# First layer norm left unscaled until the sampled q, the copies of qT and the exponential; softmax by tiles of 128 pixels

## The chip, the cores and the metric

One Trainium2 chip runs the same program on eight cores, one image of the batch on each. The cores exchange nothing. The metric is the device time in microseconds of the slowest core. A profiled execution gives a span (first to last instruction) for every core, and the trace shown here is that of the slowest one, core 5 unless another is named.

The engines are named as the profile names them: PE is the matrix engine (PEld its weight loads), DVE the vector engine, ACT the scalar engine, POOL the GpSimd engine, SP the engine that issues most transfers.

## The reference

For each image x of 128 channels and 16 x 16 pixels (256 tokens of 128 channels):

```python
x = x + conv0(ln_c(x))                  # deformable attention
t = tokens(x); t = t + ffn0(ln_t(t))    # 8 experts, top 2, each 128 -> 512 -> 128 with gelu
x = image(t); x = x + conv1(ln_c(x))    # channel attention from max and mean
t = tokens(x); t = t + ffn1(ln_t(t))    # 8 experts, top 2

# conv0, ln_c(v) = (v - mean) / sqrt(var + eps) over the channels of a token
q = w_q @ x
t = gelu(q[..., ::4, ::4] * w_off1 + b_off1)      # 16 sampled positions
off = tanh(w_off2 @ t) * 4.0                      # per group of 16 channels
kv = w_kv @ grid_sample_bilinear(q, positions + off)
sim = (q * scale).T @ k                           # per head: 256 pixels x 16 positions
out = w_out @ (v @ softmax(sim).T) + b_out
```

## The kernel before, in words

Every engine has its own program, written out by hand in `attention()`, `experts(0)`, `channels()` and `experts(1)`; semaphores are the only order between engines, and each engine takes its instructions strictly in the written order.

`attention()` is a chain of small operations. The 256 tokens lie as two tiles of 128 (t = 0, 1), tokens on the partitions in `xt_in` and `xn`. `statistics(m, src)` on DVE does a BN_STATS and a BN_AGGR per tile into `mv` (mean, variance); `root(m)` on POOL raises the variance to the power -0.5 into `rstd`; `normalise(m)` then makes `xn`: tile 0 on DVE (subtract and scale), tile 1 on DVE (centred) and ACT (scaled). PE turns both tiles into channels on partitions (`turned`), ACT copies the 16 sampled columns (`xn_s`) and all 256 (`xn_c`, which lies in the buffer `acc`). Then come q at the samples (`pB`), gelu (`tg`), the masked `tm`, the offsets `th`, the distances `dist` and bilinear factors `smp`, the samples `kvf` (through `qT`, q with pixels on partitions), keys and values (`kbd`, `vbd`), the scores in `pC`, the softmax in `att` and its transpose `attT`, and the new x in `x1t`, on which the second layer norm (m = 1) works. Its result turned and rounded is `xh`, its remainder `xl`.

An expert stage (`experts(n)`) multiplies in three products of 128 x 256: high times high, low times high, high times low. The weights come as raw f32 (`raw`, six slots of one expert); `wh` is the rounded high part, made by ACT for experts 0 to 4 (`weights_hi`) and by a casting transfer from POOL for the rest; `wl`, the low part, is made by DVE or POOL (`weights_lo`), a half expert (a piece) at a time. A slot of `raw` is loaded again only after both its pieces are in `wl`. The tables `HI_PIECES`, `LO_PIECES`, `POOL_CASTS` and `POOL_LO` say how many pieces are made at which named point. DVE makes pieces 0, 1, 2, 4, 5, in this order; PE needs piece 0 for its first unit, piece 2 for its third, and POOL's piece 3 for its sixth.

`keep_clock(n)` issues n products of 512 columns whose result nobody reads; `KEEP` says how many stand where. In `experts`, DVE reads the gate logits (`choose`), makes the remainder `hl` of each unit of hidden values (`split`), and `comb`, the shares of the experts, for which POOL waits before it makes its pieces 6 and later.

## Time and profile before

| what | us |
|---|---|
| median of 3 runs | 86.74 (86.54 to 87.0) |
| the profiled execution: its time | 86.62 |
| its span on the slowest core, core 5 | 84.8 |
| spans of cores 0 to 7 | 84.4, 84.1, 84.5, 84.4, 84.5, 84.8, 84.7, 84.3 |
| busy on core 5: PE, DVE, ACT, POOL | 77.3, 60.3, 59.0, 53.4 |

The profiled execution took 1.82 us more than its longest span. Busy PE time holds the filler products of `keep_clock` (62 of them, 18.3 us), so the 91% of the page does not say that PE had useful work all the time. Start times are counted from the span's start on each core.

### The profile page before, as it was taken

To read this page: it belongs to the slowest core of one execution; us is meant where nothing else is said; L and a number is where in the kernel's file an instruction comes from. 1 tells how busy PE (TensorE), PEld (TensorE's weight loads), DVE (VectorE), ACT (ScalarE), POOL (GpSimd) and SP (SyncE) were. 2 spreads that over 40 slices of the span, in tenths; PEclk is the share of its full clock that TensorE was granted. 3 is DMA by queue.
4 is the path that set the end of the run, shared out by engine and by line. 5 is a ranking of instruction groups with operands and counts; after the bars stand their busy time and mean duration, and the time that the engine had idled before them with its cause. 6 is when DMAs were issued, how large, how long until landed. Compare 5 with 4: busy or idle time off the path is not lost.

```text
span 84.8 us, 1677 instructions; the slowest of 8 cores (84.1 to 84.8 us)
## 1 busy us (share of the span) xinstructions
PE 77.3 (91%) x544; PEld 63.4 (75%) x544; DVE 60.3 (71%) x173; ACT 59.0 (70%) x139; POOL 53.4 (63%) x61
## 2 busy tenths in 40 slices
PE   5998988989999999999999979789999999999940
PEld 2333636454899999999999634529999999999930
DVE  1252488877887735669998736538798997999880
ACT  4215697793799999999899123734987995886700
POOL 1030050658978989999968098595019999998300
PEclk9999999999999999999999999999999999999999
DMA  1369999998999999999999782430000174000001
GB/s 27 108 174 216 309 309 336 305 276 288 263 288 301 290 332 307 315 365 354 313 346 267 259 340 87 99 149 8 0 0 4 36 184 163 0 0 0 0 0 62
DMA packets 4920, 15.86 MB, mean 187 GB/s; under 512 B 552, under 2 KB 1200, under 8 KB 4912
## 3 DMA queue, kind: packets, MB, share of 16 engines
q1 hardware_dynamic: 3040, 9.58, 37.1%
q0 software_dynamic: 1584, 5.77, 23.7%
q10 hardware_dynamic: 288, 0.41, 1.8%
q8 instruction: 4, 0.07, 0.3%
q14 instruction: 4, 0.03, 0.2%
HBM read 15.62 MB, written 0.14 MB: 186 GB/s over the span
## 4 chain that ended last, share of the span: by engine, by line
PE 43%; POOL 26%; issue 18%; DVE 8%; ACT 1%; POOLq 0%; DVEq 0%; ACTq 0%
POOL wl L974 14%; PE pH L338 8%; POOL wh L979 7%; PE pY L508 5%; PE pY L504 4%; PE pY L505 4%; PE pH L445 4%; PE pH L446 4%; PE pH L447 4%; POOL rstd L984 3%; POOL acc L999 2%; DVE xn L742 1%; PE pA L361 1%; PE pH L387 1%; PE pH L372 1%
## 5 line engine op out<-in xcount | busy, mean ns | idle before, releaser
L974 POOL TENSOR_TENSOR wl<-raw,wh 128x512 fp32r<-128x512 f32 x27 | 34.2, 1288 | 9.7 <-DVE comb L898 4.8
L664 ACT ACTIVATE pH<-pH,par 128x256 f32<-128x256 f32 x60 | 24.1, 450 | 3.8 <-PE pH L447 2.1
L910 DVE TENSOR_TENSOR hl<-pH,hh 128x512 fp32r<-128x512 f32 x30 | 20.4, 689 | 5.2 <-ACT hh L673 4.8
L338 PE MATMUL pH<-idle 128*128 128x512 bf16 x62 | 18.3, 432 | 0.9 <-DVE idle L953 0.9
L504 PE MATMUL pY<-hh,wh 128*128 128x256 f32 x64 | 18.3, 287 | 0.0
L508 PE MATMUL pY<-hl,wh 128*128 128x256 f32 x64 | 18.1, 283 | 0.0
L505 PE MATMUL pY<-hh,wl 128*128 128x256 f32 x64 | 17.8, 279 | 0.0
L445 PE MATMUL pH<-xh,wh 128*128 128x256 f32 x56 | 16.0, 286 | 0.0
L446 PE MATMUL pH<-xh,wl 128*128 128x256 f32 x56 | 15.8, 283 | 0.0
L447 PE MATMUL pH<-xl,wh 128*128 128x256 f32 x56 | 15.8, 282 | 0.0
L673 ACT ACTIVATE hh<-pH 128x512 fp32r<-128x512 f32 x19 | 11.4, 600 | 1.6
L338 PEld LDWEIGHTS pH<-idle 128*128 128x128 bf16 x62 | 6.8, 113 | 7.4 <-issue 2.8
L505 PEld LDWEIGHTS pY<-hh,wl 128*128 128x128 f32 x64 | 12.1, 190 | 0.0
L504 PEld LDWEIGHTS pY<-hh,wh 128*128 128x128 f32 x64 | 12.1, 189 | 0.0
L508 PEld LDWEIGHTS pY<-hl,wh 128*128 128x128 f32 x64 | 12.0, 187 | 0.0
L447 PEld LDWEIGHTS pH<-xl,wh 128*128 128x128 f32 x56 | 10.7, 190 | 0.0
L446 PEld LDWEIGHTS pH<-xh,wl 128*128 128x128 f32 x56 | 10.7, 190 | 0.0
L445 PEld LDWEIGHTS pH<-xh,wh 128*128 128x128 f32 x56 | 10.6, 189 | 0.0
L999 POOL TENSOR_TENSOR acc<-acc,prod 128x256 f32<-128x256 f32 x10 | 7.4, 737 | 1.8 <-DVE prod L924 1.6
L908 DVE CAST hh<-pH 128x512 fp32r<-128x512 f32 x11 | 7.5, 683 | 0.8 <-ACT pH L664 0.7
L984 POOL TENSOR_TENSOR rstd<-mv,half 128x2 f32<-128x2 f32 x4 | 2.9, 716 | 8.1 <-DVE mv L735 8.1
L924 DVE SCALAR_TENSOR_TENSOR prod<-pY,par,cb 128x256 f32<-128x256 f32 x15 | 7.2, 477 | 0.7 <-issue 0.6
(212 smaller groups left out, 112.1 us busy)
## 6 DMA issues: line engine op xcount, KB each, us to landing
raw<-in_weights SPq DMA_DIRECT2D x16, 512.0 KB, 8.7
wh<-in_weights POOLq DMA_DIRECT2D x11, 512.0 KB, 15.4
cb<-comb_rows SPq DMA_DIRECT2D x2, 384.0 KB, 5.2
par<-in_params ACTq DMA_DIRECT2D x1, 249.5 KB, 6.7
par<-in_params ACTq DMA_DIRECT2D x1, 152.0 KB, 3.0
xt_in<-in_xt SPq DMA_DIRECT2D x1, 128.0 KB, 2.8
x_c<-in_x SPq DMA_DIRECT2D x1, 128.0 KB, 6.6
out<-x_moe SPq DMA_DIRECT2D x1, 128.0 KB, 1.8
```

Source lines behind the costliest of these rows:

```text
L338: mm(pH[1][:], idle[:].to_broadcast([P, P]), idle[:].to_broadcast([P, 4 * P]), start=True, stop=True)
L445: mm(bank, hi, mh, start=first, stop=False)
L446: mm(bank, lo, mh, start=False, stop=False)
L447: return mm(bank, hi, ml, start=False, stop=last)
L504: mm(y, hi, ring(hh, K)[:, part], start=j == 0, stop=False)
L505: mm(y, lo, ring(hh, K)[:, part], start=False, stop=False)
L508: last = mm(y, hi, ring(hl, K)[:, part], start=False, stop=j == J - 1)
L664: last = fn(one, one, ACT.Gelu, bias=col(f"b1_{n}")[:, t:t + 1])
L673: fn(ring(hh, K), unit_bank(u), ACT.Copy).then_inc(hi_act, 1)
L910: tt(ring(hl, K), unit, ring(hh, K).bitcast(F32), ALU.subtract).then_inc(lo_done, 1)
L974: tt(w_rows(wl, i), raw_rows(i), w_rows(wh, i).bitcast(F32), ALU.subtract).then_inc(w_lo["pool"], 1)
L999: tt(acc[:], (resid[n] if e == 0 else acc)[:], prod[:, e % 2], ALU.add).then_inc(acc_done, 1)
```

## The change

The first layer norm no longer multiplies by `rstd` before the products. Its tile 0 is now made by ACT as mean minus x as soon as that tile's mean is there, and its tile 1 by DVE with the same sign; neither waits for POOL. What is linear in x stays unscaled. The scale comes in where it is needed: `rstd` is turned to a row by two transposes of a broadcast column (`r_row`), and the sampled q is multiplied by it and by -1 on DVE (`q_s`); the two tiles of `qT` are copied with `rstd` as the scale; and the exponential takes `rstd` as its scale, after the maximum has been subtracted. The signs left in keys and values are made good by `minus_group`.

The softmax is now done tile by tile, each with its own maximum, sum and reciprocal, and the scores of tile 1 lie in another bank (`pY[1]`). ACT loads the gelu table behind the copy of `attT`, no longer ahead of it. The rounding of gate weights (`gate_parts`) stands behind the second layer norm. The tables of pieces and fillers are changed.

```diff
-HI_PIECES = dict(dist=2, samples=2, x1t=3, xh=1, gelu=(0, 0, 1, 1))
-LO_PIECES = dict(samples=1, kv=1, sim=1, norm1=1, resid=1)
+HI_PIECES = dict(dist=2, samples=2, x1t=2, xh=2, gelu=(0, 0, 1, 1))
+LO_PIECES = dict(samples=0, kv=1, sim=1, norm1=1, resid=2)
-KEEP = dict(start=12, offsets=7, samples=4, kv=1, softmax=7, norm=7, input=2, outer=4, first=1, q=1)
+KEEP = dict(start=9, offsets=7, samples=4, kv=1, softmax=(4, 2), norm=7, input=2, outer=4, q=1)
...
                 turned(pH[0], 0).then_inc(xn0_mm, 1)
-                keep_clock(KEEP["first"])
+                pe.wait_ge(root_done, 1)
+                for t in range(TT):
+                    last = transpose(tile(pY[1], t), rstd[:, t:t + 1].to_broadcast([P, P]), ident)
+                last.then_inc(r_row_mm, 1)
...
-                normalise(0)
+                act.wait_ge(mean0_done, 1)
+                fn(xn[:, 0], xt_in[:, 0], ACT.Identity, bias=mv[:, 0, 0:1], scale=-1.0).then_inc(xn0_done, 1)
...
-                act.wait_ge(q_s_mm, 1)
-                fn(tg[:], pB[:, 0:POS], ACT.Gelu, bias=col("b_off1"), scale=col("w_off1")).then_inc(tg_done, 1)
+                act.wait_ge(q_s_done, 1)
+                fn(tg[:], q_s[:], ACT.Gelu, bias=col("b_off1"), scale=col("w_off1")).then_inc(tg_done, 1)
...
-                fn(qT[:], pY[0][:, 0:PIX], ACT.Copy).then_inc(qT_done, 1)
+                act.wait_ge(root_done, 1)
+                for t in range(TT):
+                    last = fn(tile(qT, t), tile(pY[0], t), ACT.Copy, scale=rstd[:, t:t + 1])
+                last.then_inc(qT_done, 1)
...
-                    fn(part, part, ACT.Exp).then_inc(exp_done, 1)
-                load_table(ACT.Gelu)
+                    fn(part, part, ACT.Exp, scale=rstd[:, t:t + 1]).then_inc(exp_done, 1)
                 act.wait_ge(attT_mm, 1)
                 fn(tile(attT, 0), pA[:, 0:P], ACT.Copy).then_inc(attT0_sb, 1)
+                load_table(ACT.Gelu)
...
-                normalise(0, [xt_in[:, t] for t in range(TT)])
+                dve.wait_ge(var_done, 1)
+                ts(xn[:, 1], xt_in[:, 1], mv[:, 1, 0:1], -1.0, ALU.subtract, ALU.mult).then_inc(xn1_done, 1)
...
+                dve.wait_ge(r_row_mm, 1)
+                nc.vector.tensor_copy(r_row[:].rearrange("p (u v) -> p u v", u=GRID), sampled(pY[1][:, 0:PIX]))\
+                    .then_inc(r_row_sb, 1)
+                dve.wait_ge(r_row_sb, 1)
+                dve.wait_ge(q_s_mm, 1)
+                stt(q_s[:], pB[:, 0:POS], -1.0, r_row[:], ALU.mult, ALU.mult).then_inc(q_s_done, 1)
...
-                dve.wait_ge(sim_mm, 1)
-                link(red(mx[:], scores, AX, ALU.max))
...
                 for t in range(TT):
-                    tt(heads(att, t), heads(scores, t), spread(heads(mx, t), 2, POS), ALU.subtract)\
+                    dve.wait_ge(sim_mm, t + 1)
+                    scores = (pC, pY[1])[t][:, 0:GP].rearrange("p (g s) -> p g s", s=POS)
+                    link(red(heads(mx, t), scores, AX, ALU.max))
+                    tt(heads(att, t), scores, spread(heads(mx, t), 2, POS), ALU.subtract)\
                         .then_inc(cent_done, 1)
                 for t in range(TT):
                     dve.wait_ge(exp_done, t + 1)
-                    last = red(heads(sm, t), heads(att, t), AX, ALU.add)
-                link(last)
-                link(nc.vector.reciprocal(rs[:], sm[:]))
-                for t in range(TT):
+                    link(red(heads(sm, t), heads(att, t), AX, ALU.add))
+                    link(nc.vector.reciprocal(heads(rs, t), heads(sm, t)))
                     tt(heads(att, t), heads(att, t), spread(heads(rs, t), 2, POS), ALU.mult).then_inc(att_done, 1)
...
             pool.wait_ge(cent_done, 1)
+            weights_hi(POOL_CASTS["softmax"])
+            pool.wait_ge(att_done, TT)
             weights_lo(POOL_LO["softmax"])
-            weights_hi(POOL_CASTS["softmax"])
             root(1)
```

Three places in the order of instructions matter below. The first is the start of PE's program; `par` is the identity or w_q, `acc` the copy `xn_c`. Before:

```order
L338 MATMUL pH<-idle 128x512 x12
L344 MATMUL pH<-par,xn 128x128 x2
L338 MATMUL pH<-idle 128x512
L355 MATMUL pB<-xn_s,par 128x16
L338 MATMUL pH<-idle 128x512
L358 MATMUL pH<-acc,par 128x256
```

And of the changed kernel:

```order
L342 MATMUL pH<-idle 128x512 x9
L348 MATMUL pH<-par,xn 128x128 x2
L358 MATMUL pY<-par,rstd 128x128 x2
L362 MATMUL pB<-xn_s,par 128x16
L342 MATMUL pH<-idle 128x512
L365 MATMUL pH<-acc,par 128x256
```

Three fillers fewer stand ahead of the transposes, and the transposes of `rstd` stand where one filler stood. The second place is DVE's softmax, from the piece made ahead of it. Before:

```order
L726 TENSOR_TENSOR wl<-raw,wh 128x512
L791 TENSOR_REDUCE mx<-pH 128x16
L796 TENSOR_TENSOR att<-pH,mx 128x128 x2
L800 TENSOR_REDUCE sm<-att 128x8 x2
L802 RECIPROCAL rs<-sm 128x16
L804 TENSOR_TENSOR att<-att,rs 128x128 x2
L806 COPY attT<-pH 128x128
```

And of the changed kernel:

```order
L735 TENSOR_TENSOR wl<-raw,wh 128x512
L816 TENSOR_REDUCE mx<-pH 128x8
L817 TENSOR_TENSOR att<-pH,mx 128x128
L816 TENSOR_REDUCE mx<-pY 128x8
L817 TENSOR_TENSOR att<-pY,mx 128x128
L821 TENSOR_REDUCE sm<-att 128x8
L822 RECIPROCAL rs<-sm 128x8
L823 TENSOR_TENSOR att<-att,rs 128x128
L821 TENSOR_REDUCE sm<-att 128x8
L822 RECIPROCAL rs<-sm 128x8
L823 TENSOR_TENSOR att<-att,rs 128x128
L825 COPY attT<-pH 128x128
```

The maximum and the reciprocal are each done twice, on half as much. The third place is DVE around the end of the second layer norm and the entry into the first expert stage. Before:

```order
L740 TENSOR_SCALAR xn<-pH,mv 128x128
L742 TENSOR_SCALAR xn<-pB,mv,rstd 128x128
L726 TENSOR_TENSOR wl<-raw,wh 128x512
L838 TENSOR_TENSOR xl<-pA,xh 128x256
L842 TENSOR_TENSOR resid<-pH,xb 128x256
L726 TENSOR_TENSOR wl<-raw,wh 128x512
L852 TENSOR_REDUCE logit<-pB 128x16
```

And of the changed kernel:

```order
L753 TENSOR_SCALAR xn<-pB,mv,rstd 128x128
L831 CAST gate_parts<-par 128x2x8
L832 TENSOR_TENSOR gate_parts<-par,gate_parts 128x2x8
L735 TENSOR_TENSOR wl<-raw,wh 128x512
L857 TENSOR_TENSOR xl<-pA,xh 128x256
L861 TENSOR_TENSOR resid<-pH,xb 128x256
L735 TENSOR_TENSOR wl<-raw,wh 128x512 x2
L871 TENSOR_REDUCE logit<-pB 128x16
```

The two operations on `gate_parts`, which stood ahead of the BN_STATS, now stand behind `xn`, and two pieces instead of one stand ahead of the reading of the logits.

## Rows read from the trace of the kernel before

**Rows 1.** Busy time of a stretch by engine: PE, PEld, DVE, ACT, POOL.

```profile
30.00:35.00 5.00, 5.00 (x45) 5.00 (x44) 2.47 (x4) 4.73 (x11) 5.00 (x5) 1.00 1.05 320
```

**Rows 2.** Start of core 5 in time order: start us, us, engine.

```profile
0.94 5.30 PE L338 MATMUL pH<-idle 128*128 128x512 bf16 x12 [0.94 <-DVE idle L953]
...
4.02 0.20 DVE L735 BATCH_NORM_AGGREGATE mv<-bns 128x2 f32<-128x9 f32 x1
...
4.65 0.29 DVE L740 TENSOR_SCALAR xn<-xt_in,mv 128x128 f32<-128x128 f32 x1
...
5.60 0.40 ACT L586 ACTIVATE xn<-xn,rstd 128x128 f32<-128x128 f32 x1 [2.93 <-POOL rstd L984]
...
6.03 0.66 PE L344 MATMUL pH<-par,xn 128*128 128x128 f32 x2
...
6.73 0.18 ACT L598 ACTIVATE xn_s<-pH 128x16 f32<-128x16 f32 x1 [0.72 <-PE pH L344]
...
6.96 0.40 PE L355 MATMUL pB<-xn_s,par 128*128 128x16 f32 x2
...
7.46 0.37 ACT L604 ACTIVATE tg<-pB,par 128x16 f32<-128x16 f32 x1 [0.27 <-PE pB L355]
```

**Rows 3.** The same two points on core 6: DVE's timeline, then ACT's.

```profile
3.86 0.20 DVE L735 BATCH_NORM_AGGREGATE mv<-bns 128x2 f32<-128x9 f32 x1
...
7.05 0.37 ACT L604 ACTIVATE tg<-pB,par 128x16 f32<-128x16 f32 x1 [0.27 <-PE pB L355]
```

**Rows 4.** First load of raw weights: issue on SP, and its landing.

```profile
L318 SPq DMA_DIRECT2D raw<-in_weights x1: 333/333/333, 3.6 to 3.6; - x1
...
DMA to landing us min/median/max: 6.5/6.5/6.5
```

**Rows 5.** Softmax, timeline of core 5.

```profile
14.04 0.68 DVE L726 TENSOR_TENSOR wl<-raw,wh 128x512 fp32r<-128x512 f32 x1
...
14.79 0.42 DVE L791 TENSOR_REDUCE mx<-pH 128x16 f32<-128x256 f32 x1
...
15.62 1.26 POOL L974 TENSOR_TENSOR wl<-raw,wh 128x512 fp32r<-128x512 f32 x1 [3.06 <-DVE att L796]
15.92 0.48 DVE L800 TENSOR_REDUCE sm<-att 128x8 f32<-128x128 f32 x2 [0.18 <-ACT att L626]
...
16.44 0.25 DVE L802 RECIPROCAL rs<-sm 128x16 f32<-128x16 f32 x1
16.73 0.51 DVE L804 TENSOR_TENSOR att<-att,rs 128x128 f32<-128x128 f32 x2
```

**Rows 6.** From the exponential to the second layer norm, same timeline.

```profile
16.10 1.28 ACT L580 ACT_TABLE_LOAD   x1
...
17.50 0.26 ACT L629 ACTIVATE attT<-pA 128x128 f32<-128x128 f32 x1
17.65 0.29 DVE L806 COPY attT<-pH 128x128 f32<-128x128 f32 x1 [0.42 <-PE pH L401]
17.66 1.66 ACT L592 ACTIVATE wh<-raw 128x512 fp32r<-128x512 f32 x3
17.86 0.22 DVE L809 CAST gate_parts<-par 128x16 fp32r<-128x16 f32 x1
...
17.91 0.46 PE L406 MATMUL pB<-vo,attT 128*128 128x128 f32 x2 [0.29 <-ACT attT L629]
...
19.14 0.20 DVE L735 BATCH_NORM_AGGREGATE mv<-bns 128x2 f32<-128x9 f32 x1
```

**Rows 7.** Entry into the first expert stage, same timeline.

```profile
20.64 0.44 PE L344 MATMUL pA<-par,xn 128*128 128x128 f32 x2
...
24.12 0.69 DVE L910 TENSOR_TENSOR hl<-pH,hh 128x512 fp32r<-128x512 f32 x1 [0.26 <-ACT hh L673]
...
25.69 0.69 DVE L910 TENSOR_TENSOR hl<-pH,hh 128x512 fp32r<-128x512 f32 x1
...
26.64 0.28 PE L508 MATMUL pY<-hl,wh 128*128 128x256 f32 x1
```

More of the change, by code:

```diff
@@ L154, in metaformer @@
         xn_s = sb("xn_s", [P, POS])
+        r_row = sb("r_row", [P, POS])
+        q_s = sb("q_s", [P, POS])
+        minus_group = sb("minus_group", [P, HEADS])
         tg = sb("tg", [P, POS])
@@ L227, in metaformer @@
         stats_done, var_done, root_done = sem("stats_done"), sem("var_done"), sem("root_done")
+        mean0_done, r_row_mm, r_row_sb, q_s_done = sem("mean0_done"), sem("r_row_mm"), sem("r_row_sb"), sem("q_s_done")
         xn0_done, centred, xn1_done = sem("xn0_done"), sem("centred"), sem("xn1_done")
@@ L386, in attention @@
                 for t in range(TT):
-                    last = mm(tile(pC, t), tile(q, t), flat(kbd[:]), start=True, stop=True)
-                last.then_inc(sim_mm, 1)
+                    mm((pC, pY[1])[t][:, 0:GP], tile(q, t), flat(kbd[:]), start=True, stop=True).then_inc(sim_mm, 1)
                 pe.wait_ge(vbd_done, 1)
@@ L395, in attention @@
                     mm(x1t[t], tile(xb, t), ident, start=True, stop=False)
-                keep_clock(KEEP["softmax"])
                 heads = att[:].rearrange("p (t g) s -> p t (g s)", t=TT)
                 for t in range(TT):
+                    keep_clock(KEEP["softmax"][t])
                     pe.wait_ge(att_done, t + 1)
@@ L583, in normalise @@
             def normalise(m):
-                act.wait_ge(centred, m + 1)
+                act.wait_ge(centred, m)
                 act.wait_ge(root_done, m + 1)
@@ L735, in statistics @@
                     last = nc.vector.bn_aggr(mv[:, t], bns[:, m, t])
+                    if m == 0 and t == 0:
+                        last.then_inc(mean0_done, 1)
                 last.then_inc(var_done, 1)
@@ L762, in attention @@
                 ts(att_mask[:], group, ATT_SCALE, None, ALU.mult)
+                ts(minus_group[:], group, -1.0, None, ALU.mult)
                 dve.wait_ge(th_done, 1)
@@ L785, in attention @@
                 tt(kbd[:], spread(pA[:, 0:POS], 1, HEADS), spread(att_mask[:], 2, POS), ALU.mult).then_inc(kbd_done, 1)
-                tt(vbd[:], spread(pA[:, POS:2 * POS], 1, HEADS), spread(group, 2, POS), ALU.mult).then_inc(vbd_done, 1)
+                tt(vbd[:], spread(pA[:, POS:2 * POS], 1, HEADS), spread(minus_group[:], 2, POS), ALU.mult)\
+                    .then_inc(vbd_done, 1)
                 weights_lo(LO_PIECES["sim"])
-                dve.wait_ge(sim_mm, 1)
-                scores = pC[:, 0:TT * GP].rearrange("p (g s) -> p g s", s=POS)
-                link(red(mx[:], scores, AX, ALU.max))
                 def heads(a, t):
@@ L806, in attention @@
                 nc.vector.tensor_copy(tile(attT, 1), pH[0][:, 0:P]).then_inc(attT1_sb, 1)
+                statistics(1, x1t)
+                normalise(1, x1t)
                 dve.wait_ge(par_in, 16)
@@ L810, in attention @@
                 tt(gate_parts[:, :, 1], gates, gate_parts[:, :, 0].bitcast(F32), ALU.subtract).then_inc(dve_const, 1)
-                statistics(1, x1t)
-                normalise(1, x1t)
                 weights_lo(LO_PIECES["norm1"])
```

## The prediction, made before the changed kernel ran

> **What bounds the kernel now.** I read the busy time by stretches first. Inside the first expert stage PE is busy 5.00 of 5.00 us with 45 products [rows 1], one every 0.11 us, and 256 columns in 0.11 us is the higher of its two levels, 2.4 GHz. The second expert stage looks the same. Weights are no bound there: ACT, DVE and POOL all finish the pieces ahead of PE. So the expert stages are a block of fixed length, and whatever the attention part gains or loses at their entry should come out at the end, unless the entry itself gets a hole.
>
> I then read the timeline of the first 22 us. It is a single chain of small operations, each waiting for the one before on another engine. At its start the mean of tile 0 is there at 4.22 us (4.02 + 0.20) and that of tile 1 just before 4.65. Both tiles of `xn` must wait for POOL's power, which ends shortly before 5.60; ACT's half then takes until 6.00. PE's twelve fillers lasted until 6.24 on this core, 0.44 us each, which for 512 columns is the lower level, 1.2 GHz; the two transposes took 0.66 us, and ACT began `xn_s` at 6.73 and the gelu `tg` at 7.46 [rows 2]. On core 6 the same two points, first BN_AGGR and `tg`, are at 3.86 and 7.05, that is 3.19 us apart instead of 3.44 [rows 3]: core 5, the slowest, lost 0.25 us there.
>
> **Step 1, the start.** ACT makes tile 0 from 4.26 (0.04 us for a wait, as between the rows that follow each other here) and needs 0.40, by the row of the operation of the same size with a scale from memory [rows 2]: 4.66. DVE makes tile 1 from 4.65. It now has two scalars, and I take 0.34 for the 0.29 of the row: 4.99. Nine fillers at 0.44 end at 4.9. The transpose of tile 1 then runs from 5.03 and, at half of 0.66 plus the end of a product, is through by about 5.48. ACT begins `xn_s` at 5.52 where it was 6.73: **-1.21**.
>
> **Step 2, the detour of rstd.** The row of `rstd` needs POOL's result, which is not earlier than before. PE begins its two transposes at 5.55 and ends at 6.21, priced like the two at the lower level [rows 2]. The product of the sampled q behind them (0.40 for its two passes) overlaps them in part and ends by about 6.4. DVE's copy of 128x16 out of PSUM and the multiplication are shown by no row. The nearest is ACT's copy of 128x16, 0.18; above, DVE's CAST of 128x16 took 0.22 [rows 6], and a copy of 128x128 took 0.29. I take 0.18 and 0.19, near the rows of their size: 6.21 + 0.04 + 0.18 + 0.04 + 0.19 + 0.04 = 6.69 for the gelu, where it was 7.46. From `xn_s` to the gelu it is now 1.17 us instead of 0.73: **+0.44**. Steps 1 and 2 together give -0.77 on core 5, bounds -0.55 (all three unknowns at the wide end) and -0.9. On core 6, from the first mean: 3.19 - 2.67 = 0.52 [rows 3].
>
> **Step 3, unchanged links.** Offsets, distances, samples, keys and scores keep their order and shift whole. Two copies of half `qT` instead of one, each with a scale from memory, are 0.3 us longer together. They end before the bilinear factors, which DVE delivers later, so they cost nothing; without that cover they would cost their 0.3. ACT then reaches its first pieces at about 10.2. The raw weights land at 3.6 + 6.5 = 10.1 [rows 4]. That is just in time, and a landing up to 0.5 us later would still only push pieces that nobody waits for yet. `minus_group` (an operation of 8 elements) stands in DVE's wait for the offsets.
>
> **Step 4, the softmax.** Before, the piece ended at 14.72 and the maximum over both tiles began at 14.79, as soon as PE had both; from there to the end of the last multiplication at 17.24 it is 2.45 us [rows 5]. Now tile 0's scores come earlier, but the same DVE piece still stands ahead, so the maximum begins when it ends, 0.04 earlier beside the shift. I price: maximum 0.29 (0.42 less the 128 elements saved at 0.13 per 128), subtraction 0.28, as the multiplication of the same form (0.51 for two, 0.23 apart); sum 0.27; reciprocal 0.19 (between 0.16 and the row's 0.25); and 0.04 for each wait. In one line from the start A of the first maximum: tile 0 centred A+0.61, second maximum to A+0.83, tile 1 centred A+1.15, sum to A+1.35, reciprocal to A+1.58, tile 0 multiplied A+1.90, sum to A+2.10, reciprocal A+2.33, tile 1 multiplied **A+2.65**. The exponentials of 0.40 at the most lie beside this. So tile 1 is 0.20 later than it was and gains 0.04: -0.77 becomes **-0.61**. With both reciprocals at 0.25 it is 0.1 worse; no cost at all for the split is excluded by the two waits it adds.
>
> **Step 5, what no longer waits.** Before, ACT's table load (1.28) and dummy stood between the exponential and `attT` of tile 0, which so ran from 17.50 to 17.76, and the first product of x1t from 17.91 to 18.37 [rows 6]. Now tile 0 is copied near 16.6, long before tile 1. From the copy of tile 1, which ends at 17.94 - 0.62 = 17.32, the product needs 0.61 as before (17.76 to 18.37): 17.93. DVE has done tile 0's statistics by then, because `gate_parts` (0.22 and as much again) has left this place. BN_STATS (0.26) and BN_AGGR (0.20) end at 18.46, and the row has 19.34: **-0.88**. ACT behind the copy: load 1.28, dummy 0.2, two pieces at 1.66/3 each, 16.6 to 19.2; POOL's `rstd` is due at about 19.25. Before, three pieces ended at 19.32 with `rstd` due a good deal later; now there is some 0.1 of room; past that, each 0.1 later is 0.1 lost. POOL waits for both tiles of `att` (16.63), makes piece 3 in 1.26 us to 17.95, and behind it stands `root(1)`, due at 18.5: 0.5 us of room. The nine casting transfers behind that start as much earlier as `root(1)` does, and the two that now stand ahead of the wait start before piece 3 instead of behind it.
>
> **Step 6, the entry.** `gate_parts` and piece 2 end as `xh` comes, without a delay. The second piece behind `resid` puts 0.6 us on the reading of the logits. Of this DVE had 0.26 in hand ahead of the first `hl`, so the lateness of the rest is 0.35 to 0.4. The second `hl` ended at 26.38 and PE took it at 26.64 [rows 7], a room of 0.26 less about 0.06 for the wait. So PE stands **+0.17**. The low bound is 0 (ACT or PE ordering hides it), the high one 0.6, the whole delay.
>
> **Sum.** Core 5: -0.77 + 0.16 - 0.27 + 0.17 = -0.71, to a span of 84.1. Core 6: -0.52 + 0.16 - 0.27 + 0.17 = -0.46, from 84.7 to 84.2. The slowest of eight gains 84.8 - 84.2 = 0.6. The profiled execution has 86.62 beside 84.8, and the median of the three runs is 0.12 above it: 86.74 - 0.6 = **86.1**.
>
> **The rivals.** (a) *PE stays at the lower level for longer.* Three fillers are gone, and there are small gaps between the transposes. On core 5 a pair of transposes took 0.66 early and 0.44 later at the higher level [rows 2, 7], so a group of small products costs 0.22 more. Six such groups lie on the path up to the scores: the row of `rstd`, sampled q, offsets, samples, keys, scores. If all were slow: 6 x 0.22 = 1.3, and 86.1 + 1.3 = 87.4, slower than before. It decides from three groups on, which eat the gain. Against it: the engine has almost no idle time between 0.9 and 7 us in the new order either, and the transpose work replaces fillers nearly one for one. The Trainium skill, "TensorE: Matmul & The Clock Gate", What's actually happening, says that the throttled state is the default and that activity releases it; by that rule less filler work can only delay the rise, which is this rival with its 87.4. The start of the trace agrees, slow first and fast later. Chance 0.08. (b) *The entry costs what the attention gained.* The DVE lateness of 0.6 passes whole to PE, and ACT's copy of `xn` slips by 0.1: 86.1 + 0.5 = 86.6, no difference that can be told. For it: DVE and ACT are near full there. Against: the room seen in rows 7. Chance 0.17. (c) *The detour costs more.* The copy out of PSUM and the multiplication take 0.3 each, and the product of the sampled q does not overlap the transposes: +0.35, 86.45. Chance 0.12. (d) *The fixed block is not fixed.* Weights turn out to arrive by the clock and not by demand, so an earlier entry meets a wait later: 86.7. The raw slot of pieces 2 and 3 is free later than before, since piece 2 is now made at the second norm, but its next user is expert 7, the last of this stage. Chance 0.05. (e) The forecast holds within 0.3: chance 0.58.
>
> **How the numbers follow.** A measurement here tells about 0.5% (0.43 us) from no change. Faster by more: the forecast case nearly whole and part of (c), 0.63. Within: (b), (d), the rest of (c) and of the forecast, 0.26. Slower: (a), and the tails of (b), 0.11. The likeliest case alone spans 85.8 to 86.3. The range to hold 8 in 10 takes in (b) and (c) and, at the lower end, a start that gains its wide bound and an entry without a hole: 85.6 to 86.8.
>
> **What would show it.** In the new profile: `xn_s` beginning 1.0 to 1.2 us earlier, `tg` 0.5 to 0.8 earlier; last multiplication 0.5 to 0.65 earlier; the last BN_AGGR of the second norm near 18.5 on a core like core 5; a hole of 0.1 to 0.3 us in PE before its second unit of outputs; then PE full, and the end shifted by the same amount. Wrong would make it: fillers at 0.44 us beyond 7 us; ACT, not POOL, as what ends the wait for the second norm; idle PE between 27 and 46 us.

## The result, and the profile after

The changed kernel takes 86.0 us (median of 4 runs, 85.78 to 86.17) where the kernel before, in the same comparison, takes 86.87 (4 runs, 86.54 to 87.2). The ratio is 0.9895, with a 95% interval of 0.9865 to 0.9925: about 1% faster. The profiled execution took 85.87. In the first eight experiments below TensorE was granted less than its full clock (0.92 to 0.97 on the mean of a core), so their times, and that of the kernel before beside them, stand 2 to 3 us above these. Here are three cores of the profiled execution; before, core 5 was the slowest with 84.8.

```profile
core 0: 83.4 us, clock 1.000
core 1: 84.1 us, clock 0.995
...
core 3: 83.5 us, clock 0.994
```

The table puts the parts of the chain side by side. Each number is the start of a row less the start of the first BN_AGGR on the same core, so that the different arrival of `xt_in` (4.02 on core 5 before, 4.19 on core 1 after) drops out.

| us from the first BN_AGGR | before, most cores | before, core 5 | after, core 3 | after, core 1 (slowest) |
|---|---|---|---|---|
| `tg` begins | 3.18 | 3.44 | 2.56 | 2.56 |
| first maximum begins | 10.52 | 10.77 | 9.70 | 9.70 |
| last multiplication of the softmax ends | 12.96 | 13.22 | 12.39 | 12.69 |
| last BN_AGGR of the second norm ends | 15.07 | 15.32 | 14.21 | 14.52 |
| `xh` of the first expert stage begins | 16.84 | 17.09 | 15.98 | 16.29 |
| from there to the second stage's `xh` | 35.75 | 35.76 | 36.06 | 36.03 |
| from there to the last operation | 25.24 to 25.33 | 25.33 | 25.0 | 25.01 |

From core 5 before to core 1 after this adds up to +0.17 (later `xt_in`), -0.80 up to `xh`, +0.27 in the first expert stage and the channel attention, and -0.32 in the last part: -0.68, which is the 0.7 between the spans 84.8 and 84.1.

The start of core 1 in time order answers to [rows 2]:

```profile
0.93 3.96 PE L342 MATMUL pH<-idle 128*128 128x512 bf16 x9 [0.93 <-DVE idle L972]
4.19 0.20 DVE L744 BATCH_NORM_AGGREGATE mv<-bns 128x2 f32<-128x9 f32 x1
4.42 0.40 ACT L601 ACTIVATE xn<-xt_in,mv 128x128 f32<-128x128 f32 x1 [1.75 <-DVE mv L744]
...
4.93 0.74 POOL L1003 TENSOR_TENSOR rstd<-mv,half 128x2 f32<-128x2 f32 x1 [4.09 <-DVE mv L744]
4.96 0.52 PE L348 MATMUL pH<-par,xn 128*128 128x128 f32 x2
5.53 0.18 ACT L604 ACTIVATE xn_s<-pH 128x16 f32<-128x16 f32 x1 [0.70 <-PE pH L348]
...
5.72 0.43 PE L358 MATMUL pY<-par,rstd 128*128 128x128 f32 x2 [0.24 <-POOL rstd L1003]
...
6.26 0.17 DVE L772 COPY r_row<-pY 128x16 f32<-128x16 f32 x1 [0.88 <-PE pY L358]
...
6.47 0.17 DVE L776 SCALAR_TENSOR_TENSOR q_s<-pB,r_row 128x16 f32<-128x16 f32 x1
6.75 0.40 ACT L610 ACTIVATE tg<-q_s,par 128x16 f32<-128x16 f32 x1 [0.76 <-DVE q_s L776]
```

`xn_s` now begins 1.34 us after the first BN_AGGR, where it was 2.71 on core 5 before. PE's transposes of `rstd` wait for POOL (0.24), and the two operations on DVE follow; from `xn_s` to `tg` it is 1.22 us instead of 0.73 (7.46 less 6.73 in [rows 2]). The softmax of the same core answers to [rows 5]:

```profile
13.30 0.68 DVE L735 TENSOR_TENSOR wl<-raw,wh 128x512 fp32r<-128x512 f32 x1
...
13.64 1.15 ACT L597 ACTIVATE wh<-raw 128x512 fp32r<-128x512 f32 x2 [0.81 <-DMA raw<-in_weights]
13.89 0.29 DVE L816 TENSOR_REDUCE mx<-pH 128x8 f32<-128x128 f32 x1
14.21 0.29 DVE L817 TENSOR_TENSOR att<-pH,mx 128x128 f32<-128x128 f32 x1
...
14.86 0.68 ACT L635 ACTIVATE att<-att,rstd 128x128 f32<-128x128 f32 x2
...
16.59 0.29 DVE L823 TENSOR_TENSOR att<-att,rs 128x128 f32<-128x128 f32 x1
```

Here is something that the forecast did not hold. Tile 0 is centred at 14.50, but the exponential begins at 14.86. ACT stood 0.81 us in a wait for the landing of the second load of raw weights, so its two pieces of `wh` ran from 13.64 to 14.79, and a copy (`vo`) behind them to 14.96. On core 3 the load had landed in time, and the exponential begins as soon as tile 0 is centred:

```profile
12.45 1.13 ACT L597 ACTIVATE wh<-raw 128x512 fp32r<-128x512 f32 x2
...
14.25 0.93 ACT L635 ACTIVATE att<-att,rstd 128x128 f32<-128x128 f32 x2
```

That is the 0.30 between the two columns of the table from the softmax on. It belongs to this execution: core 2 lost 0.10 in the same way, the other six cores nothing, and in the second trace of the same kernel (the changed kernel again, below) no core lost more than 0.02. The second norm and the entry, core 1, answer to [rows 6] and [rows 7]:

```profile
16.55 0.28 ACT L637 ACTIVATE attT<-pA 128x128 f32<-128x128 f32 x1 [1.01 <-PE pA L406]
...
16.84 1.28 ACT L585 ACT_TABLE_LOAD   x1
...
17.30 0.29 DVE L825 COPY attT<-pH 128x128 f32<-128x128 f32 x1 [0.42 <-PE pH L406]
...
18.51 0.20 DVE L744 BATCH_NORM_AGGREGATE mv<-bns 128x2 f32<-128x9 f32 x1
...
19.60 0.40 ACT L591 ACTIVATE xn<-xn,rstd 128x128 f32<-128x128 f32 x1 [0.22 <-POOL rstd L1003]
...
20.07 0.18 DVE L832 TENSOR_TENSOR gate_parts<-par,gate_parts 128x16 fp32r<-128x16 f32 x1
...
20.48 0.38 ACT L658 ACTIVATE xh<-pA 128x256 fp32r<-128x256 f32 x1 [0.48 <-PE pA L348]
20.55 0.69 DVE L735 TENSOR_TENSOR wl<-raw,wh 128x512 fp32r<-128x512 f32 x1 [0.31 <-issue]
...
21.16 0.42 DVE L857 TENSOR_TENSOR xl<-pA,xh 128x256 fp32r<-128x256 f32 x1
...
21.82 1.29 DVE L735 TENSOR_TENSOR wl<-raw,wh 128x512 fp32r<-128x512 f32 x2
...
23.03 0.18 DVE L871 TENSOR_REDUCE logit<-pB 128x16 f32<-128x32 f32 x1
...
25.56 0.68 DVE L929 TENSOR_TENSOR hl<-pH,hh 128x512 fp32r<-128x512 f32 x1
...
26.30 0.39 PE L513 MATMUL pY<-hl,wh 128*128 128x256 f32 x1
```

ACT waits for POOL's `rstd` (0.22), not POOL for ACT, so the table load is out of the way. But piece 2 begins only at 20.55, after 0.31 us that the profile calls issue, and `xl` begins 0.68 us behind `xh`, where it was 0.42 in every core before. Inside the stage PE is full, as in [rows 1] (busy PE, PEld, DVE, ACT, POOL of a stretch):

```profile
30.00:35.00 5.00, 5.00 (x45) 5.00 (x44) 2.47 (x5) 4.72 (x12) 5.00 (x6) 1.00 1.04 312
```

Full is not the same as equally fast. These are the first and the last output product of the second expert stage, on core 5 before:

```profile
60.72 0.28 PE L504 MATMUL pY<-hh,wh 128*128 128x256 f32 x1
...
81.30 0.28 PE L508 MATMUL pY<-hl,wh 128*128 128x256 f32 x1
```

And on core 1 of the changed kernel:

```profile
60.37 0.29 PE L509 MATMUL pY<-hh,wh 128*128 128x256 f32 x1
...
80.61 0.28 PE L513 MATMUL pY<-hl,wh 128*128 128x256 f32 x1
```

Both traces have the same 174 products from the one to the other, in 20.58 us before and 20.24 after. PE, never idle in either and at a granted clock of 1.00 in both, takes them about 1.6% closer together. This is the whole of the 0.3 us of the last part. The first stage has the same: 184 products in 21.57 us before and 21.48 after, although the changed kernel is held up twice in its entry (below); without that it is 21.25 to 21.33, in the run with both pieces of DVE's work moved.

### The profile page after: what moved, and what is told of

It reads as the page before. It is cut to its first block, busy times and chain, and to the rows that moved or that the text cites. A ratio compares the mean times of both kernels' runs of the same rounds, so it can differ in the third digit from the quotient of the medians.

```text
span 84.1 us, 1677 instructions; the slowest of 8 cores (83.4 to 84.1 us)
## 1 busy us (share of the span) xinstructions
PE 75.6 (90%) x541; PEld 62.3 (74%) x541; DVE 60.5 (72%) x177; ACT 59.3 (71%) x140; POOL 52.9 (63%) x61
## 4 chain that ended last, share of the span: by engine, by line
PE 33%; POOL 23%; issue 17%; DMA 14%; DVE 6%; ACT 3%; SPq 1%; POOLq 0%; DVEq 0%
POOL wl L993 13%; DMA raw<-in_weights 11%; POOL wh L998 6%; PE pY L513 5%; PE pY L510 4%; PE pY L509 4%; PE pH L450 4%; PE pH L452 4%; PE pH L451 4%; DMA xt_in<-in_xt 4%; POOL rstd L1003 3%; POOL acc L1018 2%; ACT wh L597 1%; PE pH L342 1%; DVE xn L753 1%
## 5 line engine op out<-in xcount | busy, mean ns | idle before, releaser
L342 PE MATMUL pH<-idle 128*128 128x512 bf16 x57 | 16.4, 419 | 0.9 <-DVE idle L972 0.9
L342 PEld LDWEIGHTS pH<-idle 128*128 128x128 bf16 x57 | 6.2, 111 | 6.2 <-issue 1.9
L998 POOL DMA_DIRECT2D wh<-in_weights x11 | 6.1, 583 | 2.6 <-DVE att L817 2.6
```

Source lines behind the costliest of these rows:

```text
L342: mm(pH[1][:], idle[:].to_broadcast([P, P]), idle[:].to_broadcast([P, 4 * P]), start=True, stop=True)
L998: nc.gpsimd.dma_start(flat(wh[e // E][:, e % E]), weights_in[e // E, e % E])\
```

## The experiments

The theory after the result: the attention part gains by the earlier start and by the table load that left the path; the entry gives part of it back through DVE. The rivals: that the start alone, or the rest alone, made the gain; that the entry's loss belongs to the second piece rather than to `gate_parts`; that the softmax by tiles brings nothing; that the loads of raw weights set the pace.

The first eight are read by the parts of the chain more than by their times. From `tg` to `xh` most of these parts repeat to 0.01 or 0.02 us from core to core. Diffs are given in part.

**The changed kernel again**, without an edit.

> The changed kernel once more, on the same chip as the runs below. Theory: the layer norm, the softmax and the table load gain 1.1 us up to the second norm and the entry into the first expert stage gives 0.4 back, so it should be 0.6 to 0.9 us faster than before. In the first trace the products of both expert stages also followed each other about 1% closer than in the trace of before, worth 0.2 us in each stage. If that belongs to the change, it should be there again; if it belongs to the execution or the chip, it should be gone or have another size.

Measured: 89.4 us (88.79 to 89.68) beside 89.84 (89.29 to 90.2) of the kernel before. `tg` begins 2.55 to 2.89 us after the first BN_AGGR, `xh` 15.98 to 16.33, `xl` 0.68 behind it. The parts are those of the table, and the spread of 0.3 over the cores is in the start: on core 2, where `tg` is at 2.89, PE's transposes of `rstd` took 0.69 us, and on core 3, with 2.56, they took 0.43. The two ranges of times overlap, so they alone don't show the gain. The closer products in the expectation are there again: the last part takes 25.00 to 25.12 on the four cores whose clock was full in it.

**The start alone.** The kernel before, with the first norm, the detour of `rstd` and nine fillers of the changed one; softmax, pieces and `gate_parts` as before. Against the kernel before:

```diff
-KEEP = dict(start=12, offsets=7, samples=4, kv=1, softmax=7, norm=7, input=2, outer=4, first=1, q=1)
+KEEP = dict(start=9, offsets=7, samples=4, kv=1, softmax=7, norm=7, input=2, outer=4, q=1)
...
-                    fn(part, part, ACT.Exp).then_inc(exp_done, 1)
+                    fn(part, part, ACT.Exp, scale=rstd[:, t:t + 1]).then_inc(exp_done, 1)
```

> Only the first layer norm's part of the change (centred tokens, row of rstd, scale in qT and in the exponential, nine fillers instead of twelve); softmax over both tiles, table load, gate weights, pieces and POOL's order as before. Theory A (the gain of the start is handed on whole): the gelu of the offsets 0.5 to 0.8 us earlier, the entry into the first expert stage 0.5 to 0.8 earlier, 0.5 to 0.7 us faster than before. Theory B (the parts need each other: without the later table load the softmax waits for the scalar engine): the entry only 0.2 to 0.3 earlier and the time within 0.3 us of before.

Measured: 89.79 (88.97 to 90.34), no difference from 89.84. `tg` has its full gain (2.55 to 2.86), but the first maximum begins 7.56 to 7.80 us behind it, where it was 7.33 before and 7.14 in the changed kernel; `xh` comes at 16.61 to 17.16 (before 16.84). Core 3 shows where it went, ACT and DVE in time order:

```profile
10.62 0.69 DVE L737 TENSOR_TENSOR wl<-raw,wh 128x512 fp32r<-128x512 f32 x1 [0.34 <-ACT wh L599]
...
12.69 1.15 ACT L599 ACTIVATE wh<-raw 128x512 fp32r<-128x512 f32 x2
...
13.42 0.69 DVE L737 TENSOR_TENSOR wl<-raw,wh 128x512 fp32r<-128x512 f32 x1 [0.24 <-ACT wh L599]
```

The chain comes earlier but the pieces in it do not: DVE, in its written order, stands in two waits for ACT's `wh` (0.34 and 0.24), and the maximum stands behind it. So where the pieces stand is part of what the start is worth. That the piece in the samples' place alone does it is read from these waits; no run moved only that one.

**The rest alone.** The changed kernel with the first norm, the twelve fillers, gelu, `qT` and exponential of the kernel before. Against the changed kernel:

```diff
-KEEP = dict(start=9, offsets=7, samples=4, kv=1, softmax=(4, 2), norm=7, input=2, outer=4, q=1)
+KEEP = dict(start=12, offsets=7, samples=4, kv=1, softmax=(4, 2), norm=7, input=2, outer=4, first=1, q=1)
...
-                act.wait_ge(q_s_done, 1)
-                fn(tg[:], q_s[:], ACT.Gelu, bias=col("b_off1"), scale=col("w_off1")).then_inc(tg_done, 1)
+                act.wait_ge(q_s_mm, 1)
+                fn(tg[:], pB[:, 0:POS], ACT.Gelu, bias=col("b_off1"), scale=col("w_off1")).then_inc(tg_done, 1)
```

> Everything of the change except the first layer norm's part: softmax tile by tile, gelu table behind the copy of attT, gate weights behind the second norm, the new tables of pieces and POOL's new order; twelve fillers and the old norm. Theory A (forecast terms as the first trace has them: -0.1 before the maximum, +0.24 for the split, -0.27 up to the second norm, +0.4 at the entry): the entry 0.15 us earlier, then 0.4 lost, so 0.2 to 0.3 us slower than before. Theory B (the split and the table load are a gain of their own): 0.1 to 0.4 us faster than before.

Measured: 89.63 (89.2 to 90.01). With `tg` at 3.19 as before, the maximum begins at 10.36 and `xh` at 16.60: 0.24 gained without the start. Neither half gives what both give (0.86 at `xh`): the start alone gives 0.23 at best, the rest alone 0.24. `xl` is 0.42 behind `xh` here, though `gate_parts` and piece 2 stand at the same place; the 0.31 us of issue time are missing. Core 2:

```profile
20.14 0.18 DVE L814 TENSOR_TENSOR gate_parts<-par,gate_parts 128x16 fp32r<-128x16 f32 x1
20.23 0.68 DVE L728 TENSOR_TENSOR wl<-raw,wh 128x512 fp32r<-128x512 f32 x1
```

**`gate_parts` early.** The two operations stand in DVE's wait for the samples.

```diff
@@ behind the bilinear factors
+                link(nc.vector.tensor_copy(gate_parts[:, :, 0], gates))
+                tt(gate_parts[:, :, 1], gates, gate_parts[:, :, 0].bitcast(F32), ALU.subtract).then_inc(dve_const, 1)
@@ behind normalise(1)
-                link(nc.vector.tensor_copy(gate_parts[:, :, 0], gates))
-                tt(gate_parts[:, :, 1], gates, gate_parts[:, :, 0].bitcast(F32), ALU.subtract).then_inc(dve_const, 1)
```

> The changed kernel with the rounding of the gate weights moved from behind the second norm into the vector engine's wait for the samples. Theory A (the hole of 0.24 us in front of the third product kind of the first unit comes from the two gate operations, which push piece 2 and with it xl): the hole goes, xl begins as soon as xh is there, 0.2 to 0.25 us faster than the changed kernel. Theory B (piece 2 alone is enough to hold xl): the hole stays at 0.2 or so, and so does the time.

Measured: 89.07 (88.5 to 89.33) beside 89.4 of the changed kernel and 89.84 of before; the ranges of the first two overlap. Up to `xh` nothing moves; from there the remainder follows at 0.41 instead of 0.68 and the logits are read at 2.29 instead of 2.55. Core 3:

```profile
20.68 0.42 DVE L857 TENSOR_TENSOR xl<-pA,xh 128x256 fp32r<-128x256 f32 x1 [0.18 <-ACT xh L658]
```

DVE now waits for `xh` (0.18), it is no longer late. But this doesn't make the two operations the cause. The rest alone, the joint softmax and the kernel without the detour all have them behind the second norm, and `xl` is 0.41 or 0.42 behind `xh` in all three. What makes `xl` 0.27 us late is the idle 0.31 us in front of piece 2, which the changed kernel has on every core and these three have on none. Each of the three has fewer instructions on DVE ahead of this place; why that matters is open. Moving `gate_parts` away takes the loss away too.

**The table load ahead again.**

```diff
                     fn(part, part, ACT.Exp, scale=rstd[:, t:t + 1]).then_inc(exp_done, 1)
+                load_table(ACT.Gelu)
                 act.wait_ge(attT_mm, 1)
                 fn(tile(attT, 0), pA[:, 0:P], ACT.Copy).then_inc(attT0_sb, 1)
-                load_table(ACT.Gelu)
```

> The changed kernel with the gelu table load put back ahead of ACT's copy of attT for tile 0. Theory A (the later table load is what shortens the way from the last multiplication to the second norm): the copy begins only when load and dummy are through, about 0.4 us later, and the way from the last multiplication to the last BN_AGGR goes from 1.83 back towards 2.1 us. Theory B (it is the gate operations' move that shortened it): it stays at 1.83, or within 0.1 of it, since tile 0 has time until tile 1 is copied.

Measured: 88.63 (3 runs) beside 89.17 of before (one run). From the last multiplication to the last BN_AGGR 2.14 us instead of 1.83 (before 2.11), `xh` at 16.30 instead of 15.98. Core 5:

```profile
15.49 1.28 ACT L585 ACT_TABLE_LOAD   x1
...
16.89 0.26 ACT L638 ACTIVATE attT<-pA 128x128 f32<-128x128 f32 x1
...
17.30 0.46 PE L411 MATMUL pB<-vo,attT 128*128 128x128 f32 x2 [0.32 <-ACT attT L638]
```

With `gate_parts` still out of this place, the whole 0.3 is back. So the later table load is needed for the gain of step 5. Whether `gate_parts` could have stayed isn't shown: no run has the late table load with the two operations in their old place.

**The joint softmax.** Maximum and reciprocal over both tiles, scores in one bank; exponential scaled and table load late as in the changed kernel.

```diff
-                    link(red(heads(sm, t), heads(att, t), AX, ALU.add))
-                    link(nc.vector.reciprocal(heads(rs, t), heads(sm, t)))
+                    last = red(heads(sm, t), heads(att, t), AX, ALU.add)
+                link(last)
+                link(nc.vector.reciprocal(rs[:], sm[:]))
+                for t in range(TT):
```

> The changed kernel with the softmax over both tiles at once (one maximum, one reciprocal, scores in one bank); table load, gates and pieces stay as changed. Theory A (the split costs 0.24 us on DVE but lets ACT start on attT early enough to have its load and two pieces done when rstd comes): maximum to last multiplication 2.45 to 2.55 us instead of 2.69, but the second norm's end then waits for ACT, so the entry comes 0.2 to 0.5 us later than in the changed kernel. Theory B (ACT has room): the entry comes 0.1 to 0.2 us earlier.

Measured: 88.64 (3 runs) beside 89.17 of before (one run). The maximum at 9.85 (changed 9.70), from there to the last multiplication 2.61 (2.69), from there to the last BN_AGGR 2.17 (1.83), `xh` at 16.40 (15.98). Once the exponential has its scale, the joint form is only 0.08 shorter, and it loses 0.34 behind. Core 5 shows how:

```profile
15.92 0.49 DVE L826 TENSOR_TENSOR att<-att,rs 128x128 f32<-128x128 f32 x2
...
16.43 0.60 PE L342 MATMUL pH<-idle 128*128 128x512 bf16 x2
...
17.18 0.29 DVE L828 COPY attT<-pH 128x128 f32<-128x128 f32 x1 [0.76 <-PE pH L407]
```

The last multiplication ends at 16.41, and the transpose of tile 1 then stands behind two fillers (0.60 us), which in the form by tiles run in the time between the tiles. So the copy of tile 1 begins 0.77 us behind the last multiplication, where it is 0.42 on core 1 of the changed kernel: that is the whole 0.34. It isn't a wait for ACT, as theory A had it; from the last BN_AGGR to `xh` it is 1.77 us as in the changed kernel. A joint softmax without these two fillers was not tried, so it isn't shown that the form by tiles is the better one.

**No detour.** The sampled q goes to the gelu unscaled and with its sign turned, and a filler stands in place of the transposes of `rstd`; the kernel leaves out the scale, so the offsets and the output are other numbers.

```diff
-                act.wait_ge(q_s_done, 1)
-                fn(tg[:], q_s[:], ACT.Gelu, bias=col("b_off1"), scale=col("w_off1")).then_inc(tg_done, 1)
+                act.wait_ge(q_s_mm, 1)
+                fn(tg[:], pB[:, 0:POS], ACT.Gelu, bias=col("b_off1"), scale=col("w_off1")).then_inc(tg_done, 1)
```

> The changed kernel without the row of rstd: no transposes of rstd, no r_row, no q_s; the gelu reads the sampled q unscaled, so the offsets are computed from an unscaled and negated q, and a filler stands where the transposes stood. This measures the detour. The forecast priced it at 0.44 us; the changed kernel has 1.22 us from xn_s to the gelu against 0.73 before. Theory A: the gelu 0.45 to 0.5 us earlier and the whole chain behind it shifted as much. Theory B (ACT's first pieces or the landing of the raw weights hold the later steps): the gelu earlier by 0.45, the entry by less than 0.25.

Measured: 87.93 (3 runs) beside 89.17 of before (one run). `tg` at 2.07 at best, where the changed kernel has 2.56: the detour costs 0.48. `xh` at 15.54, 0.44 earlier: what the start saves is handed on nearly whole. Core 1, ACT:

```profile
5.19 0.18 ACT L601 ACTIVATE xn_s<-pH 128x16 f32<-128x16 f32 x1 [0.70 <-PE pH L348]
...
5.93 0.37 ACT L607 ACTIVATE tg<-pB,par 128x16 f32<-128x16 f32 x1 [0.28 <-PE pB L359]
```

**The kernel before again**, without an edit, for the last part of the span.

> The kernel before once more, unchanged, for its trace. The second expert stage took 25.24 to 25.33 us on seven cores in the first trace of before and 25.0 in the trace of the changed kernel. Theory A (that belongs to the execution): about 25.0 here too. Theory B (it belongs to the program, for instance to where its instructions lie): about 25.3 again.

Measured: 89.11. From the second stage's `xh` to the last operation 25.24 to 25.34 on its cores 4 to 7, as in the first trace. Cores 0 to 3 of the start alone have 25.06 to 25.11, of the rest alone 25.00 to 25.02, of the changed kernel again 25.00 to 25.12. These are the cores whose clock was full in that part. The 0.3 us belong to the program and not to the execution. Their cause is open: no instruction of that part was changed.

The other four are compared with 86.58 of the kernel before (median of 6 runs).

**`gate_parts` early, and the second piece of `resid` behind a later `hl`.**

```diff
-LO_PIECES = dict(samples=0, kv=1, sim=1, norm1=1, resid=2)
+LO_PIECES = dict(samples=0, kv=1, sim=1, norm1=1, resid=1, split1=1)
...
+                    if k == 1 and n == 0:
+                        weights_lo(LO_PIECES["split1"])
```

> The changed kernel with two things moved on the vector engine: the gate rounding into the wait for the samples (as in the run with that alone) and piece 5 from ahead of the logits to behind the second remainder hl of the first expert stage. Theory A (both holes of the entry, 0.24 us in front of the third product kind and 0.13 us in the second unit of outputs, come from these two): both go, logits read 0.85 us earlier against xh, and the time 0.3 to 0.4 us below the changed kernel. Theory B (PE only meets the next wait, for instance ACT's rounding): under 0.15 us.

Measured: 85.31 (85.24 to 85.38), ratio to the kernel before 0.9851 (0.9834 to 0.9867). The logits are read 1.79 us behind `xh` (changed 2.55, with `gate_parts` early alone 2.29), and from `xh` to the second `xh` it is 35.58 (changed 36.03, before 35.75). Core 1:

```profile
21.79 0.19 DVE L871 TENSOR_REDUCE logit<-pB 128x16 f32<-128x32 f32 x1
...
24.55 0.68 DVE L929 TENSOR_TENSOR hl<-pH,hh 128x512 fp32r<-128x512 f32 x1
...
25.48 0.28 PE L513 MATMUL pY<-hl,wh 128*128 128x256 f32 x1
```

PE takes the second `hl` 5.48 us behind `xh` (which begins at 20.00 on this core); in the changed kernel it is 5.82 (26.30 less 20.48), and before it was 5.53. The product behind it can be followed through all programs, and it takes the entry's loss apart:

| | us from `xh` to the product behind that one |
|---|---|
| before | 5.65 |
| changed: idle 0.31, two pieces | 6.04 |
| no idle 0.31, two pieces (rest alone, `gate_parts` early, joint softmax, no detour) | 5.79 |
| no idle 0.31, one piece (this kernel) | 5.60 |

So the idle time costs 0.25 and the second piece 0.19, together 0.44. The 0.05 between 5.65 and 5.60 fits the closer products of every program but the one before. Both losses are real. This version has the lowest ratio to the kernel before (the changed kernel has 0.9895, with an interval that just touches), but the two were never timed side by side.

**The raw load ahead of x.** SP issues the load of `x_c` one raw load later.

```diff
-                if e == 1:
+                if e == 2:
```

> The changed kernel with the load of x in channels issued behind the second load of raw weights, not ahead of it. On core 1 of the first trace, the slowest, ACT waited 0.81 us for that load and the exponential began 0.3 us late. Theory A (the order of the two transfers decides it): the second load lands 0.3 us or more earlier against its issue and no core has more than 2.70 us from the first maximum to the last multiplication. Theory B (all queues share the bandwidth, the order moves little): one or two cores of eight still have 2.8 us or more.

Measured: profiled execution 86.17, longest span 84.4. From the first maximum to the last multiplication every core now has 2.68 or 2.69, so the loss of core 1 is gone. That doesn't show that the order of the loads did it, since the changed kernel again has 2.69 to 2.71 on every core with the old order. And from `tg` to the maximum cores 5 and 7 need 7.43 and 7.32 us, where the others have 7.15. Core 5, POOL and DVE:

```profile
13.36 0.61 POOL L1027 TENSOR_TENSOR xb<-x_c,par 128x256 f32<-128x256 f32 x1 [7.71 <-DMA x_c<-in_x]
...
13.56 0.96 DVE L735 TENSOR_TENSOR wl<-raw,wh 128x512 fp32r<-128x512 f32 x1
```

The later `x_c` puts POOL's operation `xb` beside DVE's piece, and the piece, 0.68 us otherwise, takes 0.96 (1.11 on core 7). The maximum stands behind it.

**All three edits together**: `gate_parts` early, the later piece, the raw load first.

> The changed kernel with all three: gate rounding in the wait for the samples, piece 5 behind the second remainder, x in channels loaded behind the second raw weights. Theory A (independent gains): 0.35 to 0.6 us below the changed kernel, about 1.2 us below the kernel before. Theory B (the slowest core is set by something else, such as the clock at the start): no better than the two vector engine moves alone.

Measured: ratio to the kernel before 0.9859 (0.9834 to 0.9885), the same as with two edits (0.9851). `xh` to second `xh` 35.56 to 35.61, spans up to 83.6 where the two edits also have 83.6. The order of the loads brings nothing that can be told.

**Three fillers at the start instead of nine.**

```diff
-KEEP = dict(start=9, offsets=7, samples=4, kv=1, softmax=(4, 2), norm=7, input=2, outer=4, q=1)
+KEEP = dict(start=3, offsets=7, samples=4, kv=1, softmax=(4, 2), norm=7, input=2, outer=4, q=1)
```

> The changed kernel with 3 fillers at the start instead of 9, to see what the matrix engine's level costs at the start. Theory A (less work ahead of the transposes leaves it at the lower level for longer, the rival of the forecast): the gelu at 2.8 us or later behind the first BN_AGGR on all cores (2.56 at best now) and the first maximum 0.3 to 1.3 us later. Theory B (the level rises at its own time): 2.55 to 2.9 as now.

Measured: 86.7 in a single run, as the kernel before; `tg` at 2.85 on all cores, the first maximum at 10.52 to 11.06 (changed 9.70 to 10.04), `xh` at 16.80 to 17.35. PE of core 0:

```profile
5.39 0.69 PE L358 MATMUL pY<-par,rstd 128*128 128x128 f32 x2
...
7.62 1.22 PE L368 MATMUL pA<-tm,ones 128*128 128x256 f32 x2
```

The same products of `tm` take 0.70 us in the changed kernel. PE stays at the lower level up to the offsets and past them, and the whole gain of the change is gone: the mechanism of rival (a), with a price of 0.8 to 1.4 us, by one run and eight cores that agree. The trace agrees with what the prediction took for this rival from the Trainium skill, "TensorE: Matmul & The Clock Gate", What's actually happening.

## Why the prediction came out as it did, step by step

The forecast was 86.1 with a range of 85.6 to 86.8; measured were 86.0, and 0.87 us gained where 0.6 were forecast. The steps did not all hold, and the number owes more to what was not foreseen than to their sum.

**Steps 1 and 2** held. `xn_s` came 1.37 us earlier than on core 5 before (forecast 1.21) and 1.13 earlier than on the other cores before; the detour cost 0.48 by the experiment without it (forecast 0.44), with 0.17 each for DVE's copy and multiplication (taken 0.18 and 0.19). Together -0.88 against core 5 (forecast -0.77) and -0.62 against the typical core (forecast -0.52). Inside, one price was too high and the rest too low: the transposes of `rstd` took 0.43 on core 1, where the forecast had 0.66 for the lower level, and from their end to `tg` it was 0.60 instead of 0.48.

**Step 3 failed**, in both directions. It said that a landing up to 0.5 us later "would still only push pieces that nobody waits for yet", and looked at the first load alone. The second load pushed ACT, and ACT's next work in the written order is `vo` and the exponential: 0.30 lost on core 1, the slowest of the profiled execution. The loss comes and goes with the execution, not with the program. On the other side the stretch from `tg` to the maximum became 0.19 us shorter (7.33 to 7.14); the forecast gave 0.04. The start alone, with the old pieces and one softmax over both tiles, has 7.56 to 7.80 there, and the joint softmax with the moved pieces has 7.30. So the moved pieces are worth 0.26 to 0.50.

**Step 4** held in its size: 2.69 less 2.45, that is 0.24 (forecast 0.20). By tiles but without the scale (the rest alone) it is 2.65, which is the 0.20 of the forecast; the scale, which was to lie beside other work, adds the other 0.04. Added to the joint form it costs more, 0.16 (2.61). One exponential of a tile takes 0.29 to 0.31 without the scale from memory and 0.39 to 0.40 with it. The Trainium skill, "ScalarE: Activation LUTs", What ACT_TABLE_LOAD costs, says that each pointer operand adds about 93 ns; the trace agrees with 0.09.

**Step 5** held: 0.28 gained (forecast 0.27). Without the later table load all of it is gone. That `gate_parts` had to leave its place for it, as the forecast had it, was not tested.

**Step 6 failed** in the term that it put at nothing, and held in the one that it priced. The priced one is the second piece: +0.17 forecast, 0.19 measured at the second output. The other is that `gate_parts` and piece 2 end "without a delay". The two operations themselves do no harm, as three other programs show, but DVE stands idle for 0.31 us behind them, and that costs 0.25. On core 1 PE's first product with `xl` begins 1.15 us behind `xh` where it was 1.02, two such products take 0.50 instead of 0.40 us, and what follows them is 0.24 late. Another 0.03 comes up to the first outputs. At the second output the product behind the first with `hl` stands 6.04 behind `xh` instead of 5.65: +0.39, the 0.44 of both less 0.05 of the closer products. In the rest of the stage PE's closer products give more of it back. From the last output product to the second `xh` it is then 10.45 instead of 10.33, and 0.28 is left at the second `xh`.

**The fixed blocks** were forecast as unchanged. In the last part the same products take 0.3 us less. In the first stage they take about 0.28 less (21.29 without the holes, 21.57 before). That is 0.6 us which nobody foresaw and whose cause is open. On a typical core the rest of the account is 0.86 gained up to `xh` (forecast 0.63), 0.44 lost at the entry (forecast 0.17), 0.12 lost behind the first stage (forecast nothing). That leaves 0.3, where the forecast had 0.46 for such a core. So the closeness of 86.1 to 86.0 is in good part luck: the forecast of the time holds, its account of where the time would come from only in part.

**The rivals.** (b) came true in part: the entry lost 0.44, where it asked for the whole 0.6. (c) and (d) did not happen. (a) is a matter of the start: with three fillers it happens on every core, and with nine fillers its beginning shows on single cores of some executions (0.69 us for the transposes of `rstd`, `tg` 0.3 late), not in the first trace.

## What to carry to other kernels

In a chain written out in order over several engines, work made for later stages hangs in the chain's gaps, and an edit that shortens the chain has to look at it too. The earlier start alone brought `tg` 0.6 us forward and `xh` at best 0.23, because DVE waited inside the chain for pieces that had not moved. Price such filler work on the engine's next instruction that somebody waits for, a landing that it waits for included.

An edit that takes a loss away doesn't yet show what caused the loss. Moving two small operations cured 0.27 us, but three programs that kept them in place had no loss either. Compare programs that share the suspect before blaming it. And a block whose instructions nobody touched is not fixed for that reason: check its length in the new trace before crediting the gain to the change's steps.

## What the runs showed of the hardware that was not expected

- DVE's idle 0.31 us of issue ahead of an instruction that waits for nothing shown (core 1, 20.55) appears on every core of the changed kernel. It is absent in the rest alone, the joint softmax and the kernel without the detour, at the same place in the order. Its cause is open.
- PE takes the same 174 products in 20.57 us in one program and in 20.25 in another whose instructions in that part are the same, at the full granted clock and never idle. Both traces of the kernel before have the longer time, and all other programs the shorter one, wherever the clock was full.
- The raw loads land at very different times on the eight cores: in the first trace of the changed kernel the second load takes 6.5 us from its issue on core 7 and 9.0 on core 1. ACT waits 0.81 us for it on core 1 and not at all on core 3.
- A DVE operation of 128x512 that takes 0.68 us alone took 0.96 and 1.11 where an operation of POOL had begun shortly before it (the raw load ahead of x, cores 5 and 7). In the same run, where DVE's had begun first, it kept its 0.68 and POOL's took up to 1.12 instead of 0.61 (core 6).
- The level of PE at the start moves `tg` by 0.3 us from core to core (2.55 to 2.89, the changed kernel again) in one program; this is as much as one of the change's steps is worth.
